# Last stage of an attention and feed-forward kernel: column sums moved into attention, four result banks, and the statistics of a block one result later

## The edit

The four column sums move from the end of attention into its last 50 steps, each followed by its copy on VectorE one step later. Results go to four banks in turn and not two. The first block computes its four results side by side, a group of four `hc` at a time, with the sums of squares between the groups; the projections 2 and 3 follow the block. In the later blocks `stats(b)` is placed after the second result of the block and no longer after the first.

```diff
+    CROW_AT = {NSTEP - 50 + 8 * i: i for i in range(4)}
...
-    cps = [psS[0][:, 0:512], psS[0][:, 512:1024]]
+    ops = [pb[2][:], pb[3][:], psS[0][:, 0:512], psS[0][:, 512:1024]]
...
+        def c_row(i):
+            if i == 0:
+                e.wait_ge(s_tern, 64)
+            e.wait_ge(s_zc, NB)
+            if i >= 2:
+                e.wait_ge(s_cc, i - 1)
+            a = (acc1, acc0)[i // 2]
+            e.matmul(fps[i % 2][:], ones_f[:], a[:, 512 * (i % 2):512 * (i % 2) + 512],
+                     start=True, stop=True).then_inc(s_cp, 1)
...
+            if G in CROW_AT:
+                c_row(CROW_AT[G])
 
         e.wait_ge(s_ex, NSTEP)
-        prep_over(e)
-        for i, a in enumerate((acc1, acc1, acc0, acc0)):
-            if i >= 2:
-                e.wait_ge(s_cc, i - 1)
-            e.matmul(cps[i % 2], ones_f[:], a[:, 512 * (i % 2):512 * (i % 2) + 512],
-                     start=True, stop=True).then_inc(s_cp, 1)
...
-        def ffn_out(k):
+        def ffn_out(k, groups):
...
-            if k >= 2:
-                e.wait_ge(s_t, 2 * k - 3)
...
+            if groups[0] == 0:
+                if k == 0:
+                    e.wait_ge(q_w2, 16 * 8)
+                if k < 2:
+                    e.wait_ge(s_cc, k + 3)
+                if k >= 4:
+                    e.wait_ge(s_t, 2 * (k - 4) + 1)
+            for i in groups:
+                if k % 4 == 0:
+                    e.wait_ge(s_gelu, 8 * b + i + 1)
+                for hc in range(4 * i, 4 * i + 4):
+                    c = hc * 256 + (tc % 2) * 128
+                    mm = e.matmul(ops[k % 4], hT[b % 2][:, c:c + 128],
+                                  wpp[:, hc * D + half * 512:hc * D + (half + 1) * 512],
+                                  start=(hc == 0), stop=(hc == HCN - 1))
+            if groups[-1] == 7:
+                mm.then_inc(s_pj, 1)
...
         out_proj(0)
         out_proj(1)
-        for b in range(8):
+        for i in range(8):
+            for k in range(4):
+                ffn_out(k, [i])
+            for k in ([0], [1], [2, 3], [4, 5], [6, 7], [], [], [])[i]:
+                sum_squares(k)
+            if i == 6:
+                stats(0)
+        for k in range(8, 16):
+            sum_squares(k)
+        out_proj(2)
+        out_proj(3)
+        for b in range(1, 8):
             for i in range(4):
-                ffn_out(4 * b + i)
-                if b == 0 and i == 0:
-                    sum_squares(7)
-                if i == 0:
+                ffn_out(4 * b + i, list(range(8)))
+                if i == 1:
                     stats(b)
-                if 4 * b + i >= 2:
-                    out_proj(4 * b + i)
+                out_proj(4 * b + i)
                 if b + 1 < 8:
                     sum_squares(8 * b + 8 + 2 * i)
                     sum_squares(8 * b + 9 + 2 * i)
...
+        def c_copy(i):
+            a = (acc1, acc0)[i // 2]
+            e.wait_ge(s_cp, i + 1)
+            e.tensor_copy(out=a[:, 512 * (i % 2):512 * (i % 2) + 512], in_=fps[i % 2][:]).then_inc(s_cc, 1)
```

More of the change, by code:

```diff
@@ L729, in out_proj @@
             mm.then_inc(s_wo, 1)
-        def ffn_out(k):
+        def ffn_out(k, groups):
             tc, half = divmod(k, 2)
             b = tc // 2
-            if k == 0:
-                e.wait_ge(q_w2, 16 * 8)
-                e.wait_ge(s_zc, 4 * HCN)
-            if k >= 2:
-                e.wait_ge(s_t, 2 * k - 3)
[L739 to L748, removed]
+            if groups[0] == 0:
[15 more added lines that the diff above has]
+                mm.then_inc(s_pj, 1)
         def sum_squares(k):
@@ L752, in sum_squares @@
             e.wait_ge(s_hsq, k + 1)
-            if i == 0 and k:
+            if k == 0:
+                e.wait_ge(s_ue, 32)
+            elif i == 0:
                 e.wait_ge(s_hr, 2 * (k // 8))
@@ L1140, in vector_program @@
                 ternary(*PREP[G])
+            if G - 1 in CROW_AT:
+                c_copy(CROW_AT[G - 1])
         unit_copy(31)
@@ L1145, in vector_program @@
             unit_norm(31, i)
-        for i, d in enumerate((acc1, acc1, acc0, acc0)):
-            e.wait_ge(s_cp, i + 1)
-            e.tensor_copy(out=d[:, 512 * (i % 2):512 * (i % 2) + 512], in_=cps[i % 2]).then_inc(s_cc, 1)
         e.wait_ge(q_bo, 16)
@@ L1191, in gate_in @@
                 e.wait_ge(s_o, 4 * (k - 1))
-            e.scalar_tensor_tensor(out=t[:], in0=acc1[:, c], scalar=negmu[:, tc:tc + 1], in1=fps[half][:],
+            e.scalar_tensor_tensor(out=t[:], in0=acc1[:, c], scalar=negmu[:, tc:tc + 1], in1=ops[k % 4],
                                    op0=ALU.mult, op1=ALU.add).then_inc(s_t, 1)
```

## The computation

```python
xn = layernorm(x)                                  # x: (2, 8192, 1024) f32
Q, K, V = xn @ Wq + bq, xn @ Wk + bk, xn @ Wv + bv # 16 heads of 64
Q, K = rope(Q, K)
s = softmax(causal(Q K^T) / 8) V @ Wo + bo         # attention
h = gelu(xn @ ternary(W_fc).T)                     # 4096 wide
h = (h - mean(h)) * rsqrt(var(h) + 1e-5) * ln_w + ln_b
g = silu(h @ ternary(W_proj).T)                    # back to 1024
return x + s * g
```

## The kernel as it stood

| | |
|---|---|
| median of three runs | 2251.84 us |
| the profiled execution | 2255.64 us, span 2254.0 us on the slowest core |
| TensorE busy | 2026.7 us (90%) |
| ScalarE busy | 1633.5 us (72%) |
| VectorE busy | 1298.7 us (58%) |
| result matmuls, L745 | 1024 of 380 ns, 228.3 us |
| column sums, L714 | 4 of 1094 ns |
| TensorE's wait before the statistics (L766) | 7.9 us in 8 waits |

### Its profile

How to read it: one execution, slowest core, us unless ns; L and a number is a source line. 1 busy time by engine, 2 the same in 40 slices (tenths; PEclk the granted TensorE clock), 3 DMA queues, 4 the chain that set the end, 5 groups by cost and what they waited for, 6 DMA issues and landing times.

```text
span 2254.0 us, 45271 instructions; the slowest of 8 cores (2239.3 to 2254.0 us)
## 1 busy us (share of the span) xinstructions
PE 2026.7 (90%) x14220; PEld 1019.3 (45%) x14220; DVE 1298.7 (58%) x2483; ACT 1633.5 (72%) x1988; POOL 169.6 (8%) x265
## 2 busy tenths in 40 slices
PE   2799999999967779999999999999999887899998
PEld 1344444444423445545555445545555433344443
DVE  3465655656536656647565476465655623667765
ACT  1454554545538768999999999999999997655452
POOL 2010110101100110000000000000000000111110
PEclk9899999999989989999999999999999999999999
DMA  9796895987844453152242431523314441445441
GB/s 204 197 278 182 231 275 165 261 234 205 229 129 128 124 187 109 57 169 73 90 129 65 128 99 63 159 76 101 122 62 132 108 151 57 141 167 168 137 154 56
DMA packets 122703, 326.85 MB, mean 145 GB/s; under 512 B 10992, under 2 KB 47984, under 8 KB 118896
## 3 DMA queue, kind: packets, MB, share of 16 engines
q1 hardware_dynamic: 84416, 202.32, 30.6%
q0 software_dynamic: 38064, 121.65, 18.7%
HBM read 235.84 MB, written 96.47 MB: 147 GB/s over the span
## 4 chain that ended last, share of the span: by engine, by line
PE 62%; ACT 11%; DVE 10%; issue 9%; DMA 6%; another core or an unknown queue 1%; DVEq 0%; ACTq 0%; SPq 0%; POOLq 0%
PE psS L535 9%; PE psS L633 9%; PE pb L567 9%; ACT Pb L877 9%; PE pb L657 8%; PE pb L654 7%; PE pb L670 6%; PE pb L745 3%; DMA wfb<-WfT 3%; PE psS L726 1%; PE psS L519 1%; PE psS L553 1%; PE pb L681 1%; DMA masks<-mask 1%; PE psS L635 1%
## 5 line engine op out<-in xcount | busy, mean ns | idle before, releaser
L877 ACT ACTIVATE Pb<-psS,bias 128x1024 bf16<-128x1024 f32 (+3 forms) x1280 | 1153.4, 1020 | 85.7 <-PE psS L635 69.7
L633 PE MATMUL psS<-Q_sb,Ksb 64*128 64x512 bf16 (+3 forms) x1280 | 444.0, 347 | 73.1 <-ACT Pb L877 50.0
L635 PE MATMUL psS<-Q_sb,Ksb 64*128 64x512 bf16 (+3 forms) x1280 | 455.0, 356 | 0.0
L654 PE MATMUL pb<-Pb,Vsb 64*128 64x512 bf16 (+3 forms) x1280 | 351.8, 348 | 12.0 <-DVE Pb L1134 6.3
L657 PE MATMUL pb<-Pb,Vsb 64*128 64x512 bf16 (+3 forms) x1280 | 353.3, 346 | 5.1 <-DVE Pb L1134 3.6
L658 PE MATMUL pb<-Pb,Vsb 64*128 64x512 bf16 (+3 forms) x1280 | 356.6, 351 | 0.0
L670 PE MATMUL pb<-xn,wfc 64*128 64x512 bf16 x1024 | 329.2, 379 | 29.6 <-DVE zst L1120 28.6
L655 PE MATMUL pb<-Pb,Vsb 64*128 64x512 bf16 (+3 forms) x1280 | 355.4, 352 | 0.0
L681 PE MATMUL pb<-xn,wfc 64*128 64x512 bf16 x1024 | 329.7, 379 | 0.8 <-DMA xn<-xn_dram 0.8
L1134 DVE TENSOR_TENSOR Pb<-Pb,masks 128x256 bf16<-128x256 bf16 x512 | 146.7, 288 | 291.6 <-ACT Pb L877 289.0
L633 PEld LDWEIGHTS psS<-Q_sb,Ksb 64*128 64x128 bf16 x1280 | 119.3, 93 | 378.0 <-issue 356.3
(11 more groups left out here) (127 smaller groups left out, 2682.7 us busy)
## 6 DMA issues: line engine op xcount, KB each, us to landing
xt<-x_kv SPq DMA_DIRECT2D x64, 512.0 KB, 11.2
z_dram<-zst SPq DMA_DIRECT2D x128, 256.0 KB, 3.0
zb<-z_dram POOLq DMA_DIRECT2D x64, 512.0 KB, 4.8
V_dram<-Vst SPq DMA_DIRECT2D x16, 1536.0 KB, 15.9
Vsb<-V_dram SPq DMA_DIRECT2D x32, 768.0 KB, 6.8
tab<-tabk SPq DMA_DIRECT2D x16, 1024.0 KB, 8.5
gt<-WfT POOLq DMA_DIRECT2D x32, 512.0 KB, 9.6
K_dram<-kr SPq DMA_DIRECT2D x64, 256.0 KB, 6.0
```

The source lines that it names most:

```text
L633: e.matmul(b[:, 128 * a:512], Ksb[0:64, 128 * kc:128 * (kc + 1)], Q_sb[0:64, qc + 128 * a:qc + 512], start=True, stop=True)
L635: e.matmul(b[:, 512 + 128 * a:1024], Ksb[64:128, 128 * kc:128 * (kc + 1)], Q_sb[64:128, qc + 128 * a:qc + 512], start=True, stop=True, til ...
L654: e.matmul(oA, wA[0:64], pA[0:64], start=first, stop=last)
L877: e.activation(out=Pb[G % 5][:].rearrange("p (h t) -> p h t", h=2)[:, :, 128 * a:512], in_=psS[G % 2][:].rearrange("p (h t) -> p h t", h=2 ...
```

## A guess before measuring

The loop through statistics, rstd, gates and fold was to bound the last stage at about 48 us a block; five loops add 38 us, the clock up to 10, start and end nearly cancel: 2291 us, range 2262 to 2307.

## On the chip

The kernel now needs 2.0% more time.

The kernel became slower: 2301.45 us in the median against 2253.82 us of the kernel before in the same runs, a ratio of 1.0201 with a 95% interval of 1.0182 to 1.0219. The profiled execution took 2295.87 us, with a span of 2294.3 us (before: 2255.64 and 2254.0).

A forecast was written before the change was run, and what follows sets the result against it.

The forecast's parts named there:

- VectorE's and ScalarE's part: Last stage, end of statistics to fold: waits hold no TensorE work, some 38 us that nothing in the change shortens.
- The step that failed: After a fold, TensorE must run a pair of sums, which waits for that fold, and a whole result before the statistics.
- the loop that the prediction counted: Last stage, statistics, rstd, gates, fold, statistics again: 40.5 us, lengthened by 7.7 to about 48 us a block.
- 7.7 us for the loop in five blocks: Last stage: sums of squares and a result enter the loop; five loops pay fully, 5 x 7.7 = 38 us.
- up to 10 us more for the clock: Last stage: slower TensorE work after idle waits, estimated at another 2 us a block, up to 10 in all.
- a sixth loop: The first loop of the last stage, said to be lengthened as the others are; start and end nearly cancel.
- gains of 4 us at the start and 5 us at the end: Last stage: first statistics some 4 us earlier; last block's TensorE work overlaps the gates better, some 5 us.
- Its 0.9 + 7: Last stage: sums of squares 0.9 and a result 7, given as 7.7 us entering the loop in each block.
- Its 2 us for the clock in a block: Last stage: after several us idle, a projection took 2.71 us instead of 1.89; another 2 us, as an estimate.

The follow-up runs named there:

- the kernel with the later squares: Changed kernel, blocks 1 to 6: second pair of sums of squares moved behind the third result, third pair behind that projection; 2293.58 us, ratio 1.0196.
- the kernel with both loops opened: As the kernel with the later squares, and the first pair of sums of squares moved behind the statistics too; ratio 1.0066 to the kernel before.

## Review

### Why the prediction was right, and where its account was not

**The main cause.** The change put the statistics of a block one result of TensorE later, and with that lengthened loops that had no slack. In the kernel before, TensorE's own work for a block and the loop through statistics, rstd, gates and fold both took about 40 us; after the change a block took 47.7 us instead of 40.7. With the statistics put back, and all else of the change kept, the ratio to the kernel before was 0.9998 (0.9986 to 1.001); with the statistics moved alone it was 1.0222 (1.0202 to 1.0242), against 1.0201 (1.0182 to 1.0219) for the whole change.

**Right: VectorE's and ScalarE's part does not shrink.** The prediction took from the chain of waits that between the end of the statistics and the end of the fold no TensorE work is waited for, some 38 us, and that a pair of sums of squares and a whole result (7.7 us) now enter that loop. After the change that part took 37.1 us in the block shown (VectorE's variance ended at 1979.27, the fold at 2016.35) and 37.0 to 37.7 us in all seven; before it was 36.9 to 39.1 us. The block grew by 7.0 us. In the kernel before VectorE was idle for 11.8 us of a stretch of 40.4 us, but 9.1 us of that were waits inside the chain for a gelu or a tanh of ScalarE, and absorbed nothing.

**Wrong: what TensorE waits for.** The step that failed is that the first sums of squares, which need the fold, would be what TensorE waits for. It waited for the fold once, in the first of the seven loops, for 0.5 us. In each of the other six it waited 5.9 us at the second pair of sums, since only a projection stands between the statistics and that pair on TensorE, while its squares stand behind `rstd_h`, the rstd of the block, on ScalarE: two table loads of 1.28 us, two gelu and two squares after the statistics. This second loop (statistics, rstd, gelu, squares, sums, four more results, statistics) was overlooked. It was the longer one by the 0.3 to 1.1 us that the fold was done ahead of its reader. That both count was shown by opening first the one and then both. With only the wait for the squares removed the kernel took 2293.58 us, 1.0196 of the kernel before, and TensorE waited for the fold up to 4.0 us a time instead; with both removed a block fell to 43.3 us and the ratio to 1.0066. So the loop that the prediction counted was real and of the length it gave (47.7 us a block where it alone was left, against about 48); that the one it had not counted was hardly longer was luck.

**Sizes.** The prediction added 7.7 us for the loop in five blocks, up to 10 us more for the clock, and set a sixth loop against gains of 4 us at the start and 5 us at the end. (Its 0.9 + 7 makes 7.9; the 7.7 is a sums' 0.86 and a result's 6.9. Its 2 us for the clock in a block stand on a projection of 2.71 us instead of 1.89, which is 0.8, after a wait of 1.05 us.) Five times 7.7 on the time before is 2290 us, so the 2291 us held next to nothing for the clock. Measured, the clock is inside the 7.0 us, not on top of them: the wait for the squares is 5.9 us, the result after it takes 1.6 to 1.9 us longer (8.47 to 8.86 against 6.91 us in the chain), and about 1 us of wait at the statistics has gone. And all seven loops paid, from 5.9 to 7.9 us each. Seven times 7.0, less 3.1 at the start and 5.4 at the end, makes the 40.3 us between the two profiled spans. A loop too few and 0.7 us too much in each nearly made up for each other.

**The start.** The prediction said that projections could begin some 14 us earlier, but the first statistics only some 4 us, since seven groups of four results now stand ahead of them. The projections began at 1898.8 instead of 1912, and the first table load of rstd came 3.1 us earlier. Counted from the table load of the first gelu, it came after 38.9 us in the kernel before (1896.46 to 1935.34), after 34.7 in the changed one, and after 36.1 with the statistics put back (1894.19 to 1930.31). With them put back this gain of 3 us was the only one in the trace (the end took 33.7 us, as before), and it is smaller than the width of the interval, 0.9986 to 1.001.

**The table loads.** ScalarE loads one table ahead of the logarithm of `rstd_h`, none ahead of the exponential that follows, and one ahead of the next gelu, 1.28 us each; all of it lies in the loop between the statistics and the squares. The Trainium skill, on its page "ScalarE: Activation LUTs" (Table sets: the hidden batching unit), states that ln and then exp need one load, as one table set has both. The trace agrees: the exponential began at 1981.03, 0.1 us after the logarithm's end, with no load between. In "What ACT_TABLE_LOAD costs" the same page of the Trainium skill gives 1283 ns for the load and 1380 ns of drain beside it. The load agrees; of the drain this trace shows nothing: rstd's exponential ended at 1981.23, the load began at 1981.25 and the gelu at 1982.54.

### What to carry to other kernels

When two loops through different engines have one length, as here 40 us, an instruction moved later in one engine's order, to remove a wait of 1 us, lengthens whatever passes through it by all the work that now stands ahead, here 7 us a block: follow the moved result through every engine's program order up to the next time it is needed, and not only to its nearest reader. Idle time of an engine inside such a loop was no slack here. And when one wait is removed and the time stays, look in the new trace for the wait that took its place before the theory is dropped.

### What was not expected of the hardware

TensorE's granted clock did not follow the length of a wait alone. In the kernel with the later squares a wait of 3.12 us for the fold was followed by a result of 7.07 us, and the stretch from the sums to its end had the full clock, 1.00; one block later a wait of the same 3.12 us was followed by a stretch at 0.72:

```profile
2062.51 0.38 PE L768 MATMUL pb<-hsq,ones_b 128*128 128x512 bf16 x1 [3.12 <-DVE hq L1198]
...
2110.10 0.59 PE L768 MATMUL pb<-hsq,ones_b 128*128 128x512 bf16 x1 [3.12 <-DVE hq L1198]
```

In the kernel with both loops opened, waits of 2.36 us ahead of the third projection were followed by a projection of 1.89 us in some blocks and of 2.90 or 3.20 us in others. What decides it was not tried.
